# Context blocks of the second cross-attention: transposed by VectorE out of a blocked load instead of by TensorE, and the values products issued in one piece

### Which function is being tuned?

```python
h   = norm(x)
q   = h   @ L1_xattn_Wq + bq          # 16 heads of 16
k   = ctx @ L1_xattn_Wk + bk
v   = ctx @ L1_xattn_Wv + bv
att = softmax(q k^T / sqrt(16) + mask_BxS2_ik0) @ v
x   = x + att @ L1_xattn_Wo + bo
```

### What does the change do?

The context tiles of x1 no longer pass through TensorE and PSUM.

- SP loads a context tile in eight DMAs (`ctx_blocks`): one for each of four partition groups and each half of the channels. Partition 32q+j of `x1cin` receives, for every block of 32 tokens, 32 neighbouring channels of token j of the block: 512 runs of 128 bytes in each DMA, 4,096 in a tile, instead of 512 runs of 1 KB.
- DVE transposes the 32x32 blocks (`turn`, two instructions of 128x512, one for each half of the channels) into a new tile `x1cT`; the blocks are placed such that this yields channels on partitions.
- ACT and DVE split `x1cT` into hi and lo, with one instruction each of 128x1024 that reads SBUF, where there were two each of 128x512 that read PSUM.
- The fills cT0 and cT1 leave the ring, the 64 transposes leave PE, and `fill_pv` of x1's loop runs as one piece (its two halves still stand around the K projection in the first lines of span 1).
- `fill_pv` of the self-attention is one piece in all 24 tiles, after the projections that it stood around.
- Tiles 0 and 1 are loaded at moe blocks 20 and 21 (NB - 3, NB - 2) instead of 10 and 11; tile t+2 when `turn(t)` is done. `turn(0)` stands in DVE's moe program where `cT_lower(0)` stood, `turn(1)` ahead of x1's first maximum, `turn(t+2)` ahead of the eviction of the V product in tile t.

```diff
-        X1_FILLS = [(("x1", 0), k) for k in ("cT0", "cT1", "k0", "k1", "v0", "v1", "lat", "q")]
+        X1_FILLS = [(("x1", 0), k) for k in ("k0", "k1", "v0", "v1", "lat", "q")]
...
-            def fill_cT(t, i):
-                if i == 0:
-                    pe.wait_ge(ld_ctx[1][t % 2], 16 * (t // 2) + 16)
-                R1.wait_free(pe, t, f"cT{i}")
-                for tok in range(4):
-                    last = nc.tensor.transpose(R1.bank(t, f"cT{i}")[:, tok * P:tok * P + P], g.cin[:, t % 2, tok, i * P:i * P + P], ident)
-                last.then_inc(C1.fill, 1)
...
                     scores(t, 0)
                     if old:
                         fill_pv(t - 1, 0)
-                    fill_cT(t + 1, 0)
-                    fill_cT(t + 1, 1)
-                    if old:
                         fill_pv(t - 1, 1)
                     scores(t, 1)
...
-            def cT_upper(t, i):
-                R1.wait_filled(act, t, f"cT{i}")
+            def cT_upper(t):
+                act.wait_ge(C1.cT, t + 1)
                 if t > 0:
                     R1.wait_filled(act, t - 1, "v1")
-                nc.scalar.activation(g.cT_hi[:, i, :], R1.bank(t, f"cT{i}"), ACT.Copy).then_inc(C1.cT_hi, 1)
+                nc.scalar.activation(g.cT_hi[:, :, :], g.cT[:, :, :], ACT.Copy).then_inc(C1.cT_hi, 1)
...
+            def turn(t):
+                dve.wait_ge(ld_ctx[1][t % 2], 128 * (t // 2) + 128)
+                if t > 0:
+                    dve.wait_ge(C1.cT_hi, t)
+                for i in range(KD):
+                    last = nc.vector.transpose(g.cT[:, i, :], g.cin[:, t % 2, i, :])
+                last.then_inc(C1.cT, 1)
+
+            def cT_lower(t):
+                dve.wait_ge(C1.cT_hi, t + 1)
+                nc.vector.tensor_tensor(g.cT_lo[:, :, :], g.cT[:, :, :], g.cT_hi[:, :, :].bitcast(F32), ALU.subtract).then_inc(C1.cT_lo, 1)
...
                 combine(1)
+                turn(1)
                 dve.wait_ge(C1.ones, 1)
...
                     q(t + 1)
                     if t + 2 == T:
                         self_begin(dve, 1)
+                    else:
+                        turn(t + 2)
                     v(t + 1)
...
                     if front and not begun:
                         fill_qk(n + 2, "k")
-                    if back:
-                        fill_pv(n - 1, 0)
                     if front and not begun:
                         fill_qk(n + 2, "q")
...
                     if back:
-                        fill_pv(n - 1, 1)
+                        fill_pv(n - 1)
...
+            def ctx_blocks(t, s):
+                blocks = a["ctx_1024"].rearrange("b s d -> (b s) d")[512 * t:512 * t + 512, :].rearrange("(m j) (k q i) -> q k j m i", j=32, k=KD, i=32)
+                for q in range(4):
+                    for k in range(KD):
+                        sp.dma_start(X1.cin[32 * q:32 * q + 32, s, k, :].rearrange("j (m i) -> j m i", i=32), blocks[q, k]).then_inc(ld_ctx[1][s], 16)
...
-                if b in (10, 11):
+                if b in (NB - 3, NB - 2):
                     sp.wait_ge(MO.pad, 2)
-                    ctx_tile(1, b - 10, b - 10)
+                    ctx_blocks(b - NB + 3, b - NB + 3)
             store_of(NB - 1)
             for t in range(2, T):
-                R1.wait_filled(sp, t - 2, "cT1")
-                ctx_tile(1, t, t % 2)
+                sp.wait_ge(C1.cT, t - 1)
+                ctx_blocks(t, t % 2)
```

More of the change, by code:

```diff
@@ L231, in build @@
         eh_lo = [sb(f"eh_lo{i}", [P, 512], F32R) for i in range(3)]
-        assert at[0] <= u_at
+        x1cT_at = u_at - 4 * KD * 512
+        assert at[0] <= x1cT_at
         at[0] = w_mla_at
@@ L533, in build @@
         _more += [(("ff", t), "T") for t in range(6)]
-        _more += [(("x1", t), k) for t in range(T) for k in ("cT0", "q", "k1")]
+        _more += [(("x1", t), k) for t in range(T) for k in ("q", "k1")]
         RS = Ring([ps[:, i, :] for i in range(4)], FILLS, ("cT1", "q1", "K1", "K3", "v1", "v3", "v5", "v7", "T1", "rope", "k", "pv", "y", "y2", "router", "rank"),
@@ L1019, in build @@
             ones = sem("c1_ones")
+            cT = sem("c1_cT")
             cT_hi = sem("c1_cT_hi")
+            cT_lo = sem("c1_cT_lo")
             s_ps = sem("c1_s_ps")
@@ L1211, in tiles @@
                 return scores, fill_pv, fill_neg, fill_T, exponents, fill_y
-            return fill_cT, tiles
+            return tiles
         def act_x1(act):
             g = X1
-            def cT_upper(t, i):
-                R1.wait_filled(act, t, f"cT{i}")
+            def cT_upper(t):
+                act.wait_ge(C1.cT, t + 1)
                 if t > 0:
                     R1.wait_filled(act, t - 1, "v1")
-                nc.scalar.activation(g.cT_hi[:, i, :], R1.bank(t, f"cT{i}"), ACT.Copy).then_inc(C1.cT_hi, 1)
+                nc.scalar.activation(g.cT_hi[:, :, :], g.cT[:, :, :], ACT.Copy).then_inc(C1.cT_hi, 1)
             def lat(t):
@@ L1258, in tiles @@
                 for t in range(T - 1):
[L1259 to L1260 removed]
+                    cT_upper(t + 1)
                     neg(t, 0)
@@ L1353, in tiles @@
                     norm(t + 1)
-                    cT_lower(t + 1, 0)
-                    cT_lower(t + 1, 1)
+                    cT_lower(t + 1)
                     if t > 0:
@@ L1366, in tiles @@
                         self_begin(dve, 1)
+                    else:
+                        turn(t + 2)
                     v(t + 1)
                 return maximum, attend, residual
-            return cT_lower, tiles
+            return turn, cT_lower, tiles
         def pool_x1(pool):
@@ L1514, in exponents, with fill_pv @@
                 last.then_inc(SA.e_ps, 1)
[L1516 to L1523, removed]
+            def fill_pv(n):
+                pe.wait_ge(SA.exp, n + 1)
+                pe.wait_ge(SA.v_frame, 3 * span + 3)
+                RS.wait_emptied(pe, n, "v")
+                RS.wait_free(pe, n, "pv")
+                for j in range(8):
                     r, par = divmod(j, 2)
@@ L1528, in fill_pv @@
                                                 g.v[n % 3][:, 8 * hf + j, :, :].rearrange("p b d -> p (b d)"), start=True, stop=True, skip_group_check=True)
-                if half == 1:
-                    last.then_inc(SA.fill, 1)
+                last.then_inc(SA.fill, 1)
             def fill_T(n):
@@ L2361, in pe_moe @@
                     gates_T(n - NP * NB + 2)
-            for i in range(2):
-                x1_cT(0, i)
             biases(0)
@@ L2408, in act_moe, with dve_moe @@
             result(NB - 1)
-            for i in range(2):
-                x1_cT(0, i)
-        def dve_moe(dve, x1_cT):
+            x1_cT(0)
+        def dve_moe(dve, x1_turn, x1_cT):
             dve.wait_ge(MO.route, ROUTE[T, "diff"] - 1)
@@ L2506, in dve_moe @@
             dve.wait_ge(SA.x_done, T)
-            for i in range(2):
-                x1_cT(0, i)
+            x1_turn(0)
+            x1_cT(0)
             for i in range(2):
@@ L2890, in _ @@
             dve_self(dve, 0, x0)
-            x1_cT, x1_tiles = dve_x1(dve)
-            dve_moe(dve, x1_cT)
+            x1_turn, x1_cT, x1_tiles = dve_x1(dve)
+            dve_moe(dve, x1_turn, x1_cT)
             x1 = x1_tiles()
@@ L2901, in _ @@
             pe_self(pe, 0, x0)
-            x1_cT, x1_tiles = pe_x1(pe)
-            pe_moe(pe, x1_cT)
+            x1_tiles = pe_x1(pe)
+            pe_moe(pe)
             x1 = x1_tiles()
```

31 lines of the change are left out of this document (12 added, 19 removed).

### What does the profiler show before the change?

How to read it: one execution, slowest core, us unless ns; L and a number is a source line. 1 busy time by engine, 2 the same in 40 slices (tenths; PEclk the granted TensorE clock), 3 DMA queues, 4 the chain that set the end, 5 groups by cost and what they waited for, 6 DMA issues and landing times.

```text
span 1018.2 us, 26020 instructions
## 1 busy us (share of the span) xinstructions
PE 975.1 (96%) x10833; PEld 832.8 (82%) x10833; DVE 601.0 (59%) x1419; ACT 450.9 (44%) x907; POOL 168.5 (17%) x357
## 2 busy tenths in 40 slices
PE   5999999999999989999889999997999999999998
PEld 5888888888888867778669999996888888777887
DVE  5745644555332656567788787777677663465242
ACT  3333333333333365654226666663444444574241
POOL 2312212112112113323430000004112000111000
PEclk9999999999999999999979999998999999999999
DMA  9400000000000092000049999922111002000000
GB/s 318 136 12 22 1 23 21 1 2 1 2 1 1 10 369 117 2 13 13 22 104 319 374 365 378 357 91 61 36 55 43 3 2 75 2 2 1 1 21 22
DMA packets 64196, 86.47 MB, mean 85 GB/s; under 512 B 8968, under 2 KB 55504, under 8 KB 63568
## 3 DMA queue, kind: packets, MB, share of 16 engines
q1 hardware_dynamic: 62544, 80.61, 23.4%
q0 software_dynamic: 1536, 4.20, 1.3%
HBM read 75.62 MB, written 9.18 MB: 83 GB/s over the span
## 4 chain that ended last, share of the span: by engine, by line
PE 87%; DVE 7%; ACT 4%; issue 2%; DMA 0%; POOL 0%; DVEq 0%; ACTq 0%; POOLq 0%
PE ps L630 9%; PE ps L645 9%; PE ps L2334 7%; PE ps L2347 6%; PE ps L2673 6%; PE ps L1445 3%; PE ps L614 3%; PE ps L662 3%; PE ps L1160 3%; PE ps L584 3%; PE ps L682 3%; PE ps L1544 2%; PE ps L1527 2%; PE ps L1085 2%; PE ps L1484 2%; PE ps L1095 2%
## 5 line engine op out<-in xcount | busy, mean ns | idle before, releaser
L2334 PE MATMUL ps<-moe_xT,ew 128*128 128x128 f32 x736 | 91.0, 278 | 2.2 <-issue 1.2
L773 ACT ACTIVATE x0pT<-ps 128x512 f32<-128x512 f32 x64 | 38.3, 598 | 123.6 <-PE ps L645 123.6
L2334 PEld LDWEIGHTS ps<-moe_xT,ew 128*128 128x128 f32 x736 | 87.2, 194 | 3.4 <-DVE moe_xT L2423 1.9
L383 POOL TENSOR_TENSOR rn_tmp<-rn_cur,eps 128x1 f32<-128x1 f32 x48 | 13.2, 274 | 348.4 <-DVE rn_cur L377 348.2
L888 DVE TENSOR_TENSOR x0A_lo<-ps,x0A_hi 128x512 fp32r<-128x512 f32 x64 | 41.1, 685 | 31.7 <-ACT x0A_hi L764 31.7
L2673 PE MATMUL ps<-f,ffw 128*128 128x512 f32 x256 | 59.1, 390 | 0.8 <-issue 0.6
L2347 PE MATMUL ps<-ew_2hi,eh_hi 128*128 128x256 f32 x184 | 55.4, 301 | 1.9 <-DVE eh_lo L2476 1.5
L2673 PEld LDWEIGHTS ps<-f,ffw 128*128 128x128 f32 x256 | 47.8, 188 | 11.5 <-issue 0.9
L2283 DVE TENSOR_TENSOR ew_2lo<-ew,ew_2hi 128x1024 fp32r<-128x1024 f32 x46 | 55.9, 1216 | 0.0
L2533 POOL DMA_INDIRECT yg<-moe_out,slot x16 | 16.3, 1016 | 234.7 <-DMA moe_out<-moe_y 163.7
L630 PE MATMUL ps<-x0wv_hi,x0cT_hi 128*128 128x512 f32 x128 | 52.8, 413 | 0.6 <-DVE x0A_lo L888 0.6
(11 more groups left out here) (333 smaller groups left out, 2460.0 us busy)
## 6 DMA issues: line engine op xcount, KB each, us to landing
ew<-L_ffn_W_dram SPq DMA_DIRECT2D x46, 1024.0 KB, 8.0
x0cin<-ctx_dram SPq DMA_DIRECT2D x8, 512.0 KB, 4.1
x1cin<-ctx_dram SPq DMA_DIRECT2D x8, 512.0 KB, 4.0
moe_out<-moe_y SPq DMA_DIRECT2D x23, 128.0 KB, 4.5
xg<-moe_in SPq DMA_DIRECT2D x21, 128.0 KB, 8.1
moe_in<-padneg SPq DMA_DIRECT2D x2, 1024.0 KB, 13.4
maskrow<-mask_BxS_ik_dram SPq DMA_DIRECT2D x2, 1024.0 KB, 7.8
x0wk<-L_xattn_Wkv_dram SPq DMA_DIRECT2D x1, 1024.0 KB, 7.1
```

The lines of the kernel that those rows point to most:

```text
L773: nc.scalar.activation(g.pT[:, u, :], ps[:, S_BANK[u % 2], :], ACT.Exp, scale=64.0 ** -0.5).then_inc(C0.exp, 1)
L2334: last = nc.tensor.matmul(ps[:, n % 3, j * BT:j * BT + BT], ew1[b % NW][:, i, f * P:f * P + P], xT[b % 2][:, i, :], start=(i == 0), stop=( ...
```

### How long did it take before?

| | |
|---|---|
| median of three runs | 1025.22 us (1022.64 to 1028.29) |
| profiled execution, its own time | 1020.24 us |
| its span, first to last instruction | 1018.2 us, mean granted TensorE clock 0.99 |
| PE busy | 975.1 us, 96% of the span |
| DVE, ACT, POOL busy | 601.0, 450.9, 168.5 us |
| DMA | 64,196 packets, 86.47 MB; 8,968 packets under 512 B |
| the eight loads into x1cin | 512.0 KB each, 4.0 us to landing (median) |

### What was predicted before the run?

PE was taken as the bound, busy 975.1 of 1018.2 us. Terms -6.8 (x1), -6.5 (self-attention) and +0.7 (turn) sum to -12.6 us, from a median of 1025.22 to 1012.6 us; range 1006 to 1021.

### Faster or slower?

Change in run time: -0.85%.

| | before | after |
|---|---|---|
| median of the runs | 1026.34 us (4 runs) | 1015.95 us (4 runs, 1011.07 to 1020.58) |
| ratio | | 0.9915, 95% interval 0.9888 to 0.9942 |
| profiled execution, its own time | 1020.24 us | 1020.58 us |
| its span, mean granted clock | 1018.2 us, 0.990 | 1018.5 us, 0.973 |

By the ratio of the runs the change takes 0.85% off (0.6 to 1.1%); by the two medians it is -10.4 us, where -12.6 was forecast. The profiled execution of the changed kernel happens to be the longest of its four, as long as the one of before.

The account below looks back on a forecast made before the run.

Parts of the forecast that it names:

- x1's transposes and product: x1's tiles 1 to 6: transposes gone from PE and values product in one piece save 1.13 us each, -6.8 us.
- Self-attention: Self-attention tiles: joined projections and joined halves save 0.33 us in 18 tiles, 0.2 in three, 0 in three; -6.5 us.
- Rival 2: Self-attention gives nothing because PE would wait for ACT or DVE; -6.1 us, 1019.1 us in all; chance 0.14.
- turn: DVE's block transposes in x1: 0.7 us each, 1.4 a tile, hidden in middle tiles; turn(1) not hidden, +0.7 us.
- the passage: Start of x1, between combine and the first maximum, where turn(1) stands: +0.7 us, by its ends 0 to +3.9.
- Rival 3: DVE becomes x1's bound, with transposes of 2.29 us each; -0.4 us in all, 1024.8 us; chance 0.06.
- The loads: Context loads in 128-byte packets cost 0 us, at maskTi's price of at most 18 ns a packet; threshold 27 ns.
- Rival 1: Small runs cost the 71 ns of 1-KB packets, delaying moe's last store and the gather: +13, 1038 us; chance 0.08.
- the 13.7 us of room: End of moe, from issue of load 0 at about 669.6 us to the last store at 683.3; must hold two tiles' loads.
- The old loads at blocks 10 and 11 taken away: In moe, removing the earlier context loads from these blocks gives nothing, since PE is the bound there too: 0 us.
- The clock: x1's first tile: with transposes gone PE idles and the granted clock might rise later; 0 to +2 us, taken as 0.
- the three products beside keep_clock: Three self-attention tiles whose values product stands beside keep_clock: they wait for DVE anyway, so joining halves gives 0.
- the seam in x1: Between the two halves of x1's values product: joining them saves 0.11 of the 1.13 us a tile.

Follow-up runs that it names:

- the repetition: The changed kernel run again without any edit, against the kernel before: mean 1013.75 us of 6 executions, ratio 0.9896.
- the self-attention alone: The kernel before with only the self-attention's values product joined into one piece: mean 1022.77 us, ratio 0.9990 to the kernel before.

### Why was the prediction right?

The forecast was 1012.6 us, -12.6; measured -10.4, inside the range and faster with its whole interval. By its own steps:

- **x1's transposes and product, -6.8**: 17.73 in place of 18.86 is 1.13 a tile without a dip, in six tiles -6.8. Right to the hundredth.
- **Self-attention, -6.5**: the steps of the repetition without a dip give -4.5 in the first twelve of span 0, -1.5 in span 1 and -0.3 ahead of it: -6.4. Right in sum. It was not 0.33 in each: 0.54 and 0.27 in turn where qkc feeds ACT's chain, 0.32 in the other tiles without ff, about 0.1 or less beside ff. Rival 2 is wrong: waits do not absorb it. That the self-attention alone gave no time all the same is the clock's doing.
- **turn, 0.7 each, +0.7 at the passage**: 0.684 and +0.47. Rival 3 is wrong, with 1.87 us of idle time left.
- **The loads, 0**: the gather has not moved; at most 13.7 ns a packet, under maskTi's 18 and half the threshold of 27. Rival 1 did not come. Half the run length does move the gather, but by SP's issuing time: that, not the price of a packet, is what the 13.7 us of room must hold. By the Trainium skill, "DMA: Bandwidth & Descriptors", section Measured, a tile was estimated at 7.6 us; the trace shows SP issuing its eight loads in 4.0 to 5.4 us and a load landing 2.3 us after its issue at the median, so 6 to 8 us a tile: the estimate was near, but the 1.5 us that it added did not come. By the Trainium skill, "VectorE: DVE Perf Modes", section The three transpose paths, a copy that transposes by strides is 19 times slower than the DMA's own transpose when the innermost stride of the destination is large; the runs of 128 bytes here are whole at the destination, and a load landed in 2.3 us at the median, so the rule does not bear on them.
- **The old loads at blocks 10 and 11 taken away, 0 "since PE is the bound there too"**: this was probably too low. PE does wait there in the kernel before:

```profile
625.07 2.02 PE L2334 MATMUL ps<-moe_xT,ew 128*128 128x128 f32 x16 [0.62 <-issue]
```

In all three profiles with the old loads a block or two behind them take longer than the 6.62 us of their neighbours, by 0.9 to 1.3 us together; of the nine with the new loads one shows such a wait, a block later. So about -1 us may belong here. That the loads cause the wait was not tested, and the one wait without them says that they are not its only cause.
- **The clock, "0 to +2 us, taken as 0"**: this is the term that was mis-sized, and it was looked for in one place only. At x1's beginning it came as feared and stayed within its bounds: the dip there lasts 6.8 us in the three profiles with the transposes on PE and 10.2 to 13.7 in the eight with runs of 128 bytes, and the step from tile 0 to tile 1 grew from 16.9 to 17.1 us to 17.4 to 18.2 (17.07 to 17.44 between the first two profiles). But the prediction costed the three products beside keep_clock at 0 because they "wait for DVE anyway", and did not ask what the halves did for the clock while they waited: the last three steps of span 0 take 26.6 to 28.0 us in the three profiles of the changed kernel, where the two of before have 22.4 and 23.0. And it took the seam in x1 for pure gain, where a dip costs 1.4 us. The mean clock went from 0.987 to 0.989 down to 0.980 to 0.982, some 5 us by the fitted line.

The forecast's steps sum to -6.8 - 6.4 + 0.5 + 0.4 = -12.3, or some -13 if the wait in moe is counted in. The 16 executions of the changed kernel average 1014.9, 9 to 10 us below before; the 3 to 4 us between are the clock's. By the line it would be nearer 5, so 1 to 2 us of gain at equal clock remain that the steps do not account for, and are left open. The steps that were booked were right for the reasons given; that the total came so near is in part luck, since the clock's loss and the gains that were not booked have opposite signs.

### What carries over to other kernels?

Work that was taken off a busy TensorE gave its time to the hundredth here, but ask what it did for the clock: wide matmuls between pieces of narrow ones, and short pieces in a wait, may be what keeps it up. Before joining two pieces, look at what the first one fills; and compare mean granted clocks over several executions, since one profile may hold all the dips or none. A load in small runs was cheap as long as SP issued it with time to spare ahead of the next store in its queue.

### What did the runs show of the hardware that was not expected?

- The clock fell in stretches where PE shows no idle time: at the end of 128 matmuls of 18 columns, 30 ns apart (3.85 us), at one or two of the six such pieces in x1's middle tiles in 8 of 8 profiles, and at none in the four profiles with 0.95 to 1.02 us of wider matmuls in the middle; at x1's last tile, whole in all twelve, in four. The Trainium skill, "TensorE: Matmul & The Clock Gate", section HAM oscillation, explains a fall by gaps in which PE waits; here there was none.
- A 32x32-block transpose of 128x512 float32 takes DVE 0.684 us, as long as a copy from PSUM of that size (0.69).
- Packets of 128 bytes cost a DMA engine at most 13.7 ns, a fifth of the 71 ns of 1 KB.
